# Reordered ACT and DVE queues, paired products of h and W, and another chunk sequence for the last tile of a graph kernel

### What is the reference?

```python
def _laplacian(A):
    d = jnp.sum(A, axis=-1)
    dinv = 1.0 / jnp.sqrt(d)
    return A * dinv[:, None] * dinv[None, :]

def _poly(A, theta):
    t = jax.nn.sigmoid(theta)
    P = jnp.eye(N); seg = P
    for i in range(theta.shape[0]):
        seg = seg @ A
        P = P + seg * t[i]
    return P

h = jnp.maximum(_layernorm(x, axis=-1), 0.0)
S = _laplacian(adj)
S = _poly(S, theta)
S = _laplacian(S)
rank = jnp.argsort(jnp.argsort(-S, axis=-1), axis=-1)
S = S * jnp.where(rank < 4, 1.0, 0.0)
out = x + (S @ h) @ W.T + b
```

### What was edited?

- SyncE: the staged load of tile 7 is issued ahead of the third vector's store and broadcast, and W is loaded twice, on the diagonal of a zeroed 128 x 128 block (which GpSimd clears).
- ACT: the exponential of theta comes ahead of the first row sum; in the middle, `high_tile(5, 1)` and `scale_turned(6)` come ahead of the square root of the second degrees; the copy of product 1 waits for the first vector product.
- DVE, head: at block 2, `head_low` comes ahead of `low(3)`. Tile 2: its diagonal is added ahead of the first vector product, and its low parts are spread between vector products. Later `low_L(5, 1)` and `turn_next(6, 0)` move from behind the third publish to between vector products 8 and 9 of the second pass, `next_L(6)` moves ahead of `rank(0)`, and each later `next_L` comes one place earlier accordingly.
- PE: h is transposed and multiplied two tiles at a time (K of 128, a block-diagonal W), 6 products and 7 transposes instead of 11 and 12; two more idle products at the start, and 13 ahead of the last tile's transposes.
- The last tile: its column chunks are now 330 to 842, 842 to 1354 and 0 to 330, so that its diagonal is added behind the second chunk; its chosen entries are handled in pieces of 2, 5 and 4 blocks instead of 4, 4 and 3.

```diff
--- before.py
+++ after.py
...
     NC = len(BLK)
+    CH_LAST = [(MAIN - 950, MAIN - 438), (MAIN - 438, N), (0, MAIN - 950)]
+    CHOSEN = [range(0, 2), range(2, 7), range(7, NT)]
     SUMMED = {1: (), 2: (3,), 3: (4,), 4: (5, 6), 5: (7, 8), 6: (9, 10), 7: (11,)}
...
         scrap = sb("scrap", [P, 4 * ((N + 3) // 4)], mybir.dt.uint8)
-        W_sb = sb("W_sb", [F, F])
         b_bc = sb("b_bc", [P, F])
...
         prod_flat = prod[:, :, :].rearrange("p a n -> p (a n)")
-        hT = prod[0:F, 2, :]
-        WT_sb = b_bc[0:F, :]
+        PAIRS = (NT + 1) // 2
+        hT = prod[:, 2, 0:PAIRS * P]
+        WT_twice = prod[:, 2, PAIRS * P:(PAIRS + 1) * P]
+        W_twice = prod[:, 2, (PAIRS + 1) * P:(PAIRS + 2) * P]
         xc = prod[:, 2, 0:NT * F].rearrange("p (k f) -> p k f", f=F)
...
         T = ctx.enter_context(nc.psum_tensor("T", [P, 2, 512], f32))
-        chosen_ps = [T[:, 0, 0:4 * LAST], T[:, 1, 0:4 * LAST], U[1][:, 0:4 * LAST]]
+        chosen_ps = [T[:, 0, 0:2 * LAST], T[:, 1, 0:5 * LAST], U[1][:, 0:4 * LAST]]
         last_ps = U[1][0:LAST, 512:512 + F]
-        hT_ps = U[1][0:F, 0:N]
-        WT_ps = U[1][0:F, 3 * 512 - F:3 * 512]
+        hT_ps = U[1][:, 0:PAIRS * P]
+        WT_ps = U[1][:, 3 * 512 - P:3 * 512]
         g_ps = U[1][:, 0:NT * F].rearrange("p (k f) -> p k f", f=F)
...
 
-        slots = [prod[:, i, :] for i in (4, 3, 5, 0, 1)] + [V[:, 0:N]]
+        slots = [prod[:, i, :] for i in (4, 3, 5, 1, 0)] + [V[:, 0:N]]
         MV1 = NB - HEAD
...
 
-                sp.wait_ge(x_padded, 1)
+                sp.wait_ge(x_padded, 2)
                 sp.dma_start(y_out[:, 0:FULL, :], full_tiles(x)).then_inc(x_in, 16)
...
                 sp.dma_start(b_bc[:, :], b.partition_broadcast(P)).then_inc(small_in, 16)
-                sp.dma_start(W_sb[:, :], W).then_inc(small_in, 16)
+                for i in range(2):
+                    sp.dma_start(W_twice[i * F:(i + 1) * F, i * F:(i + 1) * F], W).then_inc(small_in, 16)
...
                     load_stage(6, stage_in[0])
+            sp.wait_ge(T_made, T_count(5))
+            load_stage(LATE, late_stage_in)
             store_vector(2)
             broadcast_vector(2)
-            sp.wait_ge(T_made, T_count(5))
-            load_stage(LATE, late_stage_in)
             for m in range(LATE + 1, NT):
...
 
+            nc.gpsimd.memset(ident[:, :], 0.0).then_inc(ident_zero, 1)
             nc.gpsimd.memset(y_out[:, FULL, :], 0.0).then_inc(x_padded, 1)
-            nc.gpsimd.memset(ident[:, :], 0.0).then_inc(ident_zero, 1)
+            nc.gpsimd.memset(W_twice, 0.0).then_inc(x_padded, 1)
             pool.wait_ge(ident_zero, 1)
...
             nc.gpsimd.tensor_scalar(xc, xc, 0.0, None, ALU.max).then_inc(ln_step, 1)
-            pool.wait_ge(small_in, 32)
+            pool.wait_ge(small_in, 48)
             nc.gpsimd.tensor_tensor(y_out[:, :, :], y_out[:, :, :],
...
 
-            row_sum(0)
             act.wait_ge(theta_in, 16)
             nc.scalar.activation(t[:, :], th[:, :], ACT.Exp, scale=-1.0).then_inc(th_exp, 1)
+            row_sum(0)
             act.wait_ge(T_made, 1)
...
 
+            act.wait_ge(mv_done, 1)
             copy_product(1, 1, 1)
...
             nc.scalar.activation(hT, hT_ps, ACT.Copy).then_inc(hT_copied, 1)
-            nc.scalar.activation(WT_sb[:, :], WT_ps, ACT.Copy).then_inc(hT_copied, 1)
+            nc.scalar.activation(WT_twice, WT_ps, ACT.Copy).then_inc(hT_copied, 1)
             scale_transposed(3, 1)
...
             scale_transposed(5, 1)
+            high_tile(5, 1)
+            scale_turned(6)
             act.wait_ge(rs_in, 1)
             nc.scalar.activation(w[:, :], deg2[:, :], ACT.Sqrt).then_inc(rs_sqrt, 1)
-            high_tile(5, 1)
-            scale_turned(6)
             copy_product(4, 0, 4)
...
             act.wait_ge(Llo_ready, FULL - 2 + NC)
-            for c, cols in enumerate(BLK):
+            for c, cols in enumerate(CHOSEN):
                 act.wait_ge(chosen_turned, c + 1)
-                k0, width = cols[0], min(4, NT - cols[0]) * LAST
+                k0, width = cols[0], len(cols) * LAST
                 nc.scalar.activation(chosen_T[:, k0 * LAST:k0 * LAST + width], chosen_ps[c][:, 0:width],
...
                     scale_of(i)
-                    if i == summed[0]:
+                    if i == summed[0] and k > 2:
                         low(i)
                 head_low(k, 0, 2, k + 2)
-                for i in summed[1:]:
+                for i in summed[1 if k > 2 else 0:]:
                     low(i)
...
 
-            times_vector(0, yv, 0, 1)
             dve.wait_ge(LT2_scaled, 1)
             v.tensor_tensor(LT2[:, 2 * P:3 * P], LT2[:, 2 * P:3 * P], t0_ident[:, :], ALU.add).then_inc(LT_ready, 1)
+            times_vector(0, yv, 0, 1)
+            low_L2(0)
             times_vector(0, yv, 1, 2)
-            for c in range(NC):
-                low_L2(c)
+            low_L2(1)
+            low_L2(2)
             dve.wait_ge(Llo_ready, NC)
             turn_tile(3, 1, LT)
-            times_vector(0, yv, 2, 6)
+            times_vector(0, yv, 2, 4)
             add_diagonal(3)
-            times_vector(0, yv, 6, 9)
+            times_vector(0, yv, 4, 6)
             low_L(3, 1)
             turn_next(4, 0)
-            times_vector(0, yv, 9, NT)
+            times_vector(0, yv, 6, NT)
             dve.wait_ge(mv_done, NT)
...
             add_diagonal(5)
-            times_vector(1, zv, 5, NT)
+            times_vector(1, zv, 5, 8)
+            low_L(5, 1)
+            turn_next(6, 0)
+            times_vector(1, zv, 8, NT)
             dve.wait_ge(mv_done, 2 * NT)
...
             publish_vector(2, c_col[:, :])
-            low_L(5, 1)
-            turn_next(6, 0)
-            dve.wait_ge(rs_step, 15)
-            dve.wait_ge(vec_in, 48)
...
 
+            next_L(6)
+            dve.wait_ge(rs_step, 15)
+            dve.wait_ge(vec_in, 48)
             rank(0)
             rank(1)
-            next_L(6)
+            next_L(7)
             rank(2)
             rank(3)
-            next_L(7)
+            next_L(8)
             rank(4)
             rank(5)
-            next_L(8)
+            next_L(9)
             rank(6)
-            next_L(9)
             rank(7)
...
             r = FULL
-            for n, (c0, c1) in enumerate(CH):
+            for n, (c0, c1) in enumerate(CH_LAST):
                 dve.wait_ge(tail_chunk, n + 1)
-                v.tensor_tensor(V[0:LAST, c0:c1], U[r % 2][0:LAST, c0:c1], vec_bc[0:LAST, c0:c1],
+                v.tensor_tensor(V[0:LAST, c0:c1], U[r % 2][0:LAST, n * 512:n * 512 + c1 - c0], vec_bc[0:LAST, c0:c1],
                                 ALU.mult).then_inc(slot_freed, 1)
...
                     dve.wait_ge(slot_freed, r + 3)
-                    v.max(top2[0:LAST, 0:8], V[0:LAST, 0:c1]).then_inc(top_ready, 1)
+                    v.scalar_tensor_tensor(V[0:LAST, r * P:N], ident[0:LAST, 0:LAST], diag[0:LAST, r:r + 1],
+                                           V[0:LAST, r * P:N], ALU.mult, ALU.add).then_inc(V_ready, 1)
+                    dve.wait_ge(V_ready, r + 1)
+                    v.max(top2[0:LAST, 0:8], V[0:LAST, CH_LAST[0][0]:N]).then_inc(top_ready, 1)
                     add_terms(r - 1)
             dve.wait_ge(slot_freed, r + 4)
-            v.scalar_tensor_tensor(V[0:LAST, r * P:N], ident[0:LAST, 0:LAST], diag[0:LAST, r:r + 1],
-                                   V[0:LAST, r * P:N], ALU.mult, ALU.add).then_inc(V_ready, 1)
-            dve.wait_ge(V_ready, r + 1)
-            v.max(top2[0:LAST, 8:16], V[0:LAST, CH[-1][0]:N]).then_inc(top_ready, 1)
+            v.max(top2[0:LAST, 8:16], V[0:LAST, 0:CH_LAST[2][1]]).then_inc(top_ready, 1)
             dve.wait_ge(top_ready, r + 2)
...
             dve.wait_ge(V_ready, r + 2)
-            for c0, c1 in CH:
+            for c0, c1 in ((k[0] * P, min((k[-1] + 1) * P, N)) for k in CHOSEN):
                 v.scalar_tensor_tensor(V[0:LAST, c0:c1], replaced[:, c0:c1], ABSENT, V[0:LAST, c0:c1],
...
 
-            def three_passes(p, k, c0, c1, cols):
...
-                o = U[p][0:cols, c0:c1]
+            def three_passes(p, k, c0, c1, cols, at=None):
...
+                at = c0 if at is None else at
+                o = U[p][0:cols, at:at + c1 - c0]
                 if k == MIX:
...
             pe.wait_ge(ident_ready, 1)
-            keep_busy(6)
+            keep_busy(8)
             for m, busy in enumerate((4, 3)):
...
                 pe.wait_ge(h_ready, 1)
-                for k in range(NT):
-                    mm.transpose(hT_ps[:, k * P:k * P + rows(k)], h[0:rows(k), k, :], ident[0:rows(k), 0:rows(k)])
-                pe.wait_ge(small_in, 32)
-                mm.transpose(WT_ps, W_sb[:, :], ident[0:F, 0:F]).then_inc(hT_made, 1)
+                for j in range(PAIRS):
+                    pair = h[:, 2 * j:min(2 * j + 2, NT), :].rearrange("p k f -> p (k f)")
+                    mm.transpose(hT_ps[0:pair.shape[1], j * P:(j + 1) * P], pair, ident[:, :])
```

(31 more changed lines are left out.)

### What did one profiled run look like?

How to read it: one execution, slowest core, us unless ns; L and a number is a source line. 1 busy time by engine, 2 the same in 40 slices (tenths; PEclk the granted TensorE clock), 3 DMA queues, 4 the chain that set the end, 5 groups by cost and what they waited for, 6 DMA issues and landing times. The chain is left out here.

```text
span 254.6 us, 3315 instructions
## 1 busy us (share of the span) xinstructions
PE 240.5 (94%) x1191; PEld 202.6 (80%) x1191; DVE 188.1 (74%) x306; ACT 91.0 (36%) x193; POOL 58.1 (23%) x68
## 2 busy tenths in 40 slices
PE   5989999979999999999799999999999999999936
PEld 5968888868789889889588988988978978966825
DVE  0595979979759699538797998899797959266470
ACT  3594895476512740302332340260272450020001
POOL 2000005600001200000007616707615141503200
PEclk9999999999998999999999999999999999999985
DMA  5978714731997229960650040020020000000010
GB/s 197 420 248 288 162 32 127 203 97 29 344 356 208 75 70 302 285 209 1 189 143 21 21 109 21 15 69 15 15 65 11 11 10 10 14 7 8 15 51 3
DMA packets 14426, 28.49 MB, mean 112 GB/s; under 512 B 5423, under 2 KB 9830, under 8 KB 14414
## 3 DMA queue, kind: packets, MB, share of 16 engines
q1 hardware_dynamic: 13022, 26.69, 34.0%
q0 software_dynamic: 1392, 1.66, 2.6%
HBM read 27.63 MB, written 0.71 MB: 111 GB/s over the span
## 5 line engine op out<-in xcount | busy, mean ns | idle before, releaser
L972 PE MATMUL U<-A_hi,L_lo 128*128 128x512 f32 (+3 forms) x321 | 120.1, 374 | 4.0 <-ACT prod L530 1.5
L973 PE MATMUL U<-A_lo,L_hi 128*128 128x512 f32 (+3 forms) x321 | 118.7, 370 | 0.0
L974 PE MATMUL U<-A_hi,L_hi 128*128 128x512 f32 (+3 forms) x321 | 118.6, 370 | 0.0
L972 PEld LDWEIGHTS U<-A_hi,L_lo 128*128 128x128 f32 (+1 forms) x321 | 59.8, 186 | 15.1 <-ACT prod L530 1.8
L974 PEld LDWEIGHTS U<-A_hi,L_hi 128*128 128x128 f32 (+1 forms) x321 | 59.6, 186 | 10.6
L973 PEld LDWEIGHTS U<-A_lo,L_hi 128*128 128x128 f32 (+1 forms) x321 | 59.7, 186 | 10.0
L420 POOL DMA_INDIRECT scrap<-g_scratch,scrap x20 | 22.5, 1123 | 81.6 <-DVE scrap L869 77.0
L463 ACT ACTIVATE LT<-LT,s 128x128 f32<-128x128 f32 x80 | 24.3, 389 | 36.4 <-DVE LT L692 36.4
L791 DVE CUSTOM_DVE_ANT_0 prod<-prod,vec_bc 128x1354 f32<-128x1354 f32 (+1 forms) x15 | 24.7, 1645 | 7.8 <-DMA prod<-in_adj_dram 6.8
L420 POOL DMA_INDIRECT h<-g_scratch,scrap x20 | 22.6, 1131 | 25.0 <-DVE scrap L869 20.1
L522 ACT ACTIVATE L_hi<-LT 128x1536 fp32r<-128x1536 f32 x8 | 11.9, 1487 | 32.3 <-DVE LT L741 31.5
(11 more groups left out here) (147 smaller groups left out, 198.4 us busy)
## 6 DMA issues: line engine op xcount, KB each, us to landing
prod<-in_adj_dram SPq DMA_DIRECT2D x19, 677.0 KB, 6.4
row_stage<-in_adj_dram SPq DMA_DIRECT2D x32, 160.0 KB, 5.3
vec_bc<-vec_scratch SPq DMA_DIRECT2D x3, 677.0 KB, 4.3
row_stage<-in_adj_dram SPq DMA_DIRECT2D x2, 677.0 KB, 5.0
V<-in_adj_dram SPq DMA_DIRECT2D x2, 677.0 KB
prod<-in_adj_dram SPq DMA_DIRECT2D x2, 338.5 KB
V<-in_adj_dram SPq DMA_DIRECT2D x1, 338.5 KB
y_out<-in_x_dram SPq DMA_DIRECT2D x1, 320.0 KB
```

Of the source, the lines that this page charges most:

```text
L972: mm.matmul(o, lo, A_hi[:, k, c0:c1], start=(k == 0), stop=False)
L973: mm.matmul(o, hi, A_lo[:, k, c0:c1], start=False, stop=False)
L974: return mm.matmul(o, hi, A_hi[:, k, c0:c1], start=False, stop=False)
```

### How fast was the old version?

| what | value |
| --- | --- |
| time, median of 3 runs | 256.57 us (256.38 to 260.86) |
| the profiled execution | 256.39 us, its span 254.6 us |
| PE busy | 240.5 us (94% of the span), 1191 instructions |
| PE weight load busy | 202.6 us (80%) |
| DVE busy | 188.1 us (74%) |
| ACT busy | 91.0 us (36%) |
| POOL busy | 58.1 us (23%) |
| mean granted TensorE clock | 0.976 of full speed |

### What was predicted before the run?

The prediction took TensorE to bound the kernel (240.5 of 254.6 us). Its terms, 2.2 + 1.6 + 1.6 + 1.0 + 2.0 = 8.4 us, gave 248.2 us, range 246.0 to 251.3 us.

### Faster or slower?

The kernel now needs 5.0% less time.

The changed kernel takes 244.62 us (median of 4 runs, 244.31 to 245.25) against 258.37 us of the kernel before in the same comparison; the ratio is 0.9495, 95% interval 0.9395 to 0.9596. It lies outside the forecast range, on the fast side. The kernel before scatters: 254.1 to 260.9 us in all its runs here, with mean granted clocks of 0.969 to 0.988 where the clock is on record. The changed one hardly does (0.992 to 1.000). The two profiled executions took 256.39 and 244.31 us, spans 254.6 and 242.4 us.

A forecast was written before the change was run, and what follows sets the result against it.

The forecast's parts named there:

- the head: Before tile 2: new VectorE order closes TensorE's waits of 1.2 us (block 2) and 1.5 us (product 0); 2.2 us counted.
- 0.5 us held back: Head: tile 2's first low part still waits for the vector product, so 2.2 of 2.7 us were counted.
- h and W: Transposes and products of h and W: pairing makes 7 transposes and 12 products, saving 0.5 and 1.1 us.
- the clock's share: Behind h and W: the clock's fall to 0.54 costs some 1.5 us; wide products may avoid it, 1.0 us counted.
- The middle: Tiles 5 and 6: low parts and turn move into VectorE's transfer waits; waits of 1.3 and 0.35 us go, 1.6 us.
- The tail: The end: 13 idle products hold the clock, the diagonal leaves the chain, the first chosen piece is halved; 2.0 us counted.
- The way to slower that was feared: Idle products at half clock take 6.2 us; rank(0) delays the frees, the moved turn the third vector: 259 us; slower 0.02.
- 0.5 us of the clock: Behind h and W: the clock's fall was put at some 1.5 us, of which 1.0 us was counted.

### Why was the prediction right in direction and too small in size?

**The main cause.** The kernel is TensorE's queue end to end, and the change took out nearly all of its idle and half-clock time: busy share 98% instead of 94%, mean granted clock 1.00 instead of 0.976. The piece that lets the savings ahead of tile 5 count is the order of the queues around the third vector. Before, the low part of tile 5 stood in VectorE's queue behind a pass of vector products that waits for transfers and behind the third publish, and its high part stood in ScalarE's queue behind the square root that waits for the same pass. This chain is a gate: TensorE cannot begin tile 5 before it is through (122.5 us in the kernel before), and work saved on TensorE alone doesn't hurry it. With only these orders put back in the changed kernel (VectorE's, ScalarE's and the load of tile 7) the time was 252.2 us, 7.6 us over 244.6 us: TensorE waited 3.5 us and then worked at a granted clock of 0.50, so that tile 5 took 22.8 instead of 20.0 us. With all queue orders of the three engines put back, and the paired products, idle products and new chunks all kept, the time was 255.4 us, ratio to the kernel before 0.998: together those parts gave nothing. In that trace the end was still 2.2 us shorter, but tile 5 began 0.5 us later than in the kernel before and took 2.1 us longer. The middle's orders alone, on the kernel before, gave 1.0%.

**The sum.** The forecast was 8.4 us, 256.6 to 248.2 us, range 246.0 to 251.3 us. Between the spans of the two profiled executions 12.2 us went. By stages:

| stage | forecast | by the two traces |
| --- | --- | --- |
| head up to tile 2 | 2.2 | 4.15 |
| h, W and the clock behind them | 1.6 + 1.0 | 3.33 |
| middle, tiles 5 to 9 | 1.6 | 2.53 |
| behind the last large product | 2.0 | 2.2 |

**The step that failed: the head.** It was put at 2.2 us, from two waits of 1.2 and 1.5 us less 0.5 us held back, and it gave 4.15 us. Two things were wrong. First, the forecast has no term for the start, neither for the two more idle products nor for theta's exponential, and the start gave 1.0 us. With six idle products instead of eight the changed kernel took 246.0 us, 1.36 us more: the eight instructions behind the first transposes took 1.91 instead of 1.06 us. Theta's exponential ahead of the first row sum adds some 0.7 us where there are eight idle products (the first product with A came 3.94 us behind the start of the first transposes with the exponential late, 3.20 us with it early) and nothing where there are six (4.43 us both ways), so the two shares overlap. Second, the held-back 0.5 us was not due: the two waits and the restarts behind them gave 1.37 and 1.78 us, 3.15 in all. Tile 2's first low part did stand behind the vector product, as was said, but it was made by 50.4 us, while TensorE was busy with the product before until 51.2 us. The vector product took 1.55 us where 2.73 us was expected, yet nothing was saved by that: of this product and the addition of the diagonal, the one that stands first took some 1.2 us more. In the kernel before that is the product (2.73 us), in the changed one the addition (1.45 instead of 0.28 us), and the two together take 3.0 us in each. From the timelines of VectorE, the kernel before and then the changed one:

```profile
49.86 2.73 DVE L791 CUSTOM_DVE_ANT_0 prod<-prod,vec_bc 74x1354 f32<-74x1354 f32 x1 [0.26 <-DVE w L611]
52.52 0.28 DVE L799 TENSOR_TENSOR V<-V,t_ident 128x128 f32<-128x128 f32 x1
...
46.95 1.45 DVE L804 TENSOR_TENSOR V<-V,t_ident 128x128 f32<-128x128 f32 x1 [0.27 <-ACT V L468]
48.32 1.55 DVE L797 CUSTOM_DVE_ANT_0 prod<-prod,vec_bc 74x1354 f32<-74x1354 f32 x1
```

What the 1.2 us are stays open. The Trainium skill (TensorE: Matmul & The Clock Gate, part 1) says that "the default state is throttled, and activity releases the throttle"; the start agrees with it, 0.24 us an instruction and later 0.13 us.

**h and W: the mechanism held, the clock's share was put too low.** In pairs the transposes (1.32 to 0.82 us) and products (2.58 to 1.64 us) saved 1.4 us where 1.6 was said. The clock stayed at 1.00 where it had fallen to 0.54; 1.0 us had been counted for that, and the rest of the stage's 3.33 us is 1.9 us. With only these products made narrow again the time was 247.3 us, 2.65 us more: about 2.2 us in the runs without a fall of the clock and 3.1 us in those with one. So it is a matter of chance whether the clock falls behind the narrow products, and weighing it was right in kind; but in the traced execution of the kernel before it had fallen.

**The middle: the waits were read right and valued wrongly.** TensorE's waits of 1.29 us for tile 5's low part and 0.35 us behind it were counted as 1.6 us; their stage gave 1.45 + 1.08 = 2.53 us. Of the 1.08 us, 0.87 are two waits for turned rows with their restarts, of which only the 0.35 us one had been counted. The greater error is in kind: the forecast added up all terms as if each stood by itself. For the whole change that cost little, because the change opens the gate as well. Without the gate's part the same sum would have said about 250 us where 252.2 us was measured, and for the paired products, the clock behind them and the tail it has 4.6 us where 0.4 us was measured.

**The tail: right.** Without the 13 idle products the time was 246.1 us, 1.45 us more, and the last 33 instructions, counted from the first transpose, took 4.8 us at a clock of 0.50 instead of 3.3 us at 1.00. The same page of the Trainium skill (HAM oscillation — how this bites in real kernels) says of waits long enough to bring the clock down that their cost is paid at each one. The traces agree, with 0.50 behind waits of 3.5 us ahead of tile 5 and of 3.7 and 4.3 us at the end. The way to slower that was feared, idle products at the half clock that overrun the gap, did not occur: 26 instructions took 3.06 us, and the transposes still waited 0.7 us for VectorE.

**The range.** It missed by 1.4 us at the fast end. Two terms were counted low for doubt (0.5 us in the head, 0.5 us of the clock) and the start had no term, all in one direction, and such allowances don't average out. Where the forecast started from is no part of the miss: it took 256.6 us for the kernel before, whose medians in the three comparisons were 258.4, 255.9 and 256.6 us.

### What carries over to other kernels?

For a queue that bounds the kernel, ask of each wait what its releaser itself waits for. If that is a chain that doesn't run through the bounding engine, savings ahead of the wait turn into a longer wait: here TensorE came 6.8 us sooner and the chain 4.6 us, and with all queue orders put back 1.6 us sooner and the chain 0.5 us later. Such a wait has to be opened before what is saved ahead of it counts; what is saved behind it, as at the end here, counts anyway. A wait on TensorE has a second price, the half clock that can follow it, which rows of a kernel with shorter waits don't show. Judge such a change with its parts together, and each part by taking it out of the finished kernel as well as by adding it to the old one: here the same edit measured 2.5 us one way and 7.6 us the other.

### What did the runs show of the hardware?

- With eight 128-column idle products at the start instead of six, the instructions behind them went from 0.24 to 0.13 us each sooner. By their durations (an estimate) the faster rate began between 6.0 and 7.6 us in the five executions with eight that were traced here and at about 10 us in the three with six. The granted clock of the profile reads 1.00 from 4 to 10 us in both kernels, so at the start the duration of an instruction tells what that column doesn't.
- Behind 22 back-to-back products of 64 rows and 64 columns, with TensorE busy throughout, the granted clock fell to 0.50 in two traced executions and stayed at 1.00 in a third. Of four runs of the changed kernel with such products two had a mean clock of 0.992 (247.6 and 247.9 us) and two 0.998 and 1.000 (246.7 and 247.0 us). Behind 12 products of 128 by 128 it stayed at 1.00 in every trace, but one of the four runs of the changed kernel, not traced, had a mean clock of 0.992 (245.25 us).
- Idle time of 1.3 us ahead of tile 5 left the clock at 1.00; idle time of 3.4 and 3.5 us there was followed by 5 to 6 us at 0.50 in the traced executions, and idle time of 3.7 and 4.3 us at the end by 0.50 to the last product.
